# Results formed in place, kept rows loaded during the first expert tiles, and four pieces of work reordered

### Which function is being tuned?

```python
mod = (_silu(L0_c) @ L0_wmod).reshape(8, 6, 1, -1)      # sa, ca, ga, sb, cb, gb; ga and gb kept at least 0.25 from zero
h = _layernorm(x) * (1 + ca) + sa
x = x + ga * attention(h)      # 16 heads of 64, hierarchical: blocks of 16 keys at levels pooled by 1, 2, 4, 8, 16
h = _layernorm(x) * (1 + cb) + sb
scores = softmax(h @ router_w); weights, idx = top_k(scores, 2)      # 8 experts
y = (gelu(h @ w1[e]) * (h @ v1[e])) @ w2[e]                          # 256 -> 704 -> 256, for the two chosen experts
x = x + gb * (sum(weights * y) + bias)
```

### What does the change do?

- At the start GpSimd's fills of tables wait until the first normalisation is done, and VectorE makes the modulation columns before its casts and fills.
- In each batch's first group TensorE makes the first value projection ahead of the transposes of the normalised rows of two batches earlier, and the second one ahead of the routing product. ScalarE's copies follow the same order.
- The tables between the halves no longer wait for the store of the rows after attention; the later part that writes into their tile does.
- At the end the result is formed in place of the lower gathered rows instead of in two buffers used in turn. The kept rows have a place of their own for seven of the eight batches, and all gate rows are loaded at once. Their loads are issued between the row loads of the first 14 tiles; two more come when the tiles' loads and the weights are done, and the last after the first result.

```diff
@@ -246,9 +246,12 @@
         y_high = [f32(big[:, b * TT * D:(b + 1) * TT * D]).rearrange("p (t n) -> p t n", n=D) for b in range(BATCH)]
         assert BATCH * TT * D <= SLOT
         gates = x2[:, 3, 0:TOPK * BATCH * TT].rearrange("p (k b t) -> p k b t", k=TOPK, b=BATCH)
-        xf = [xr[:, :, :], h2[:, :, :]]
-        of = YT[:, 4:8, :].rearrange("p (a b) (c n) -> p a (b c) n", a=2, c=2)
-        frow = hT[:, :, :].rearrange("p n (r d) -> p n r d", r=2)
+        xf = [xr[:, :, :], h2[:, :, :], x_sb[:, :, :]] + [
+            f32(YN_l[:, i:i + 2, :]).rearrange("p a (c n) -> p (a c) n", n=D) for i in (0, 2)] + [
+            hT[:, :, :].rearrange("p a (c n) -> p (a c) n", n=D),
+            work[:, 4 * TT * D:5 * TT * D].rearrange("p (t n) -> p t n", n=D), xr[:, :, :]]
+        scaled = [YT[:, i:i + 2, :].rearrange("p a (c n) -> p (a c) n", n=D) for i in (0, 2, 4, 6)]
+        frow = f32(YN_h[:, :, :]).rearrange("p a (c n) -> p (a c) n", n=D)
 
 
         pA = pb("pA", [P, 2, SEQ])
@@ -456,39 +461,39 @@
                 row = sp.value_load(tabi[0:1, 0, bass.ds(j, 1)], min_val=0, max_val=EXPERTS * CAP)
                 sp.dma_start(xs[:, n, :], xs_dram[bass.ds(row, P), :]).then_inc(s_xs[n], 16)
 
+            def load_kept(b):
+                sp.dma_start(xf[b],
+                             x2_dram[bass.ds(b * SEQ, SEQ), :].rearrange("(t p) d -> p t d", p=P)).then_inc(s_xf[b], 16)
+
             load_rows(0, 0)
             load_rows(1, 1)
-            with sp.Fori(0, RUN // 2 - 1) as pair:
+            for j in range(2, 14):
+                sp.wait_ge(s_tx, j - 1)
+                load_rows(j, j % 2)
+                if j == 3:
+                    sp.wait_ge(s_plan, 1)
+                    sp.wait_ge(s_x2st, 16 * BATCH)
+                    sp.dma_start(frow, rows_dram[:, 4, :].partition_broadcast(P)).then_inc(s_frow, 16)
+                if j > 3 and j % 2:
+                    load_kept((j - 5) // 2)
+            with sp.Fori(7, RUN // 2) as pair:
                 for n in range(2):
-                    sp.wait_ge(s_tx, pair * 2 + (n + 1))
-                    load_rows(pair * 2 + (n + 2), n)
+                    sp.wait_ge(s_tx, pair * 2 + (n - 1))
+                    load_rows(pair * 2 + n, n)
             sp.wait_ge(s_tx, RUN - 2)
             load_rows(RUN - 1, 0)
-
-            sp.wait_ge(s_plan, 1)
-            sp.wait_ge(s_x2st, 16 * BATCH)
-            def load_last(b, n):
-                sp.dma_start(xf[n],
-                             x2_dram[bass.ds(b * SEQ, SEQ), :].rearrange("(t p) d -> p t d", p=P)).then_inc(s_xf[n], 16)
-                sp.dma_start(frow[:, n, 0:1, :],
-                             rows_dram[bass.ds(b, 1), 4:5, :].rearrange("a r n -> (a r) n")
-                             .partition_broadcast(P)).then_inc(s_xf[n], 16)
-
-            def store_last(b, n):
+            load_kept(5)
+            sp.wait_ge(s_wl, 2 * EXPERTS)
+            load_kept(6)
+            for b in range(BATCH):
                 sp.wait_ge(s_f, b + 1)
+                if b == 0:
+                    load_kept(7)
                 sp.dma_start(out[bass.ds(b * SEQ, SEQ), :].rearrange("(t p) d -> p t d", p=P),
-                             of[:, n, :, :]).then_inc(s_out[n], 16)
-
-            load_last(0, 0)
-            load_last(1, 1)
-            with sp.Fori(0, BATCH // 2 - 1) as pair:
-                for n in range(2):
-                    store_last(pair * 2 + n, n)
-                    load_last(pair * 2 + (n + 2), n)
+                             y_low[b]).then_inc(s_out, 16)
             for n in range(2):
-                store_last(BATCH - 2 + n, n)
-            for n in range(2):
-                sp.wait_ge(s_out[n], 8 * BATCH)
+                sp.wait_ge(s_yst[n], 8 * (RUN + 1 - 2 * n))
+            sp.wait_ge(s_out, 16 * BATCH)
 
 
         @block.gpsimd
@@ -505,6 +510,7 @@
                 nc.gpsimd.tensor_tensor(r[:, :], r[:, :], halfneg[:, :], ALU.pow).then_inc(s_rs_, 1)
 
             rstd(0, mv1, rstd1, s_mv1, s_ve1, s_rs1)
+            pool.wait_ge(s_xn, 1)
             nc.gpsimd.memset(zrow[:, :], 0.0).then_inc(s_b0, 1)
             nc.gpsimd.memset(AT[:, :, :, :], 0.0).then_inc(s_b0, 1)
             nc.gpsimd.memset(MG[:, :, :, :], 0.0).then_inc(s_b0, 1)
@@ -806,10 +812,11 @@
                 if head(b):
                     act.wait_ge(s_hp, 8 * b + 8)
                     copy(hC_h[:, :, :], hC[:, :, :], s_hch)
+                if head(b):
+                    evac_v(b, 0, 0)
                 if late(b):
                     h2_copies(b - 2)
                 if head(b):
-                    evac_v(b, 0, 0)
                     both_exps(step, 0)
                     evac_v(b, 0, 1)
                     evac_v(b, 0, 2)
@@ -1138,15 +1145,17 @@
             def group0(b):
                 if head(b):
                     heads_qk(b, 0)
+                if head(b):
+                    heads_v(b, 0, (0,))
                 if late(b):
                     transposed_h2(b - 2)
                 if head(b):
-                    heads_v(b, 0, (0,))
                     scores(b, 0)
+                    heads_v(b, 0, (1,))
                 if late(b):
                     route(b - 2)
                 if head(b):
-                    heads_v(b, 0, (1, 2))
+                    heads_v(b, 0, (2,))
                 if tail(b):
                     products(b - 1, GROUPS - 1)
                 if late(b):
@@ -1326,13 +1335,6 @@
 
             stats1(0)
             normalise1(0)
-            dve.wait_ge(s_cst, 48)
-            v.tensor_copy(ident_r, ident).then_inc(s_mk, 1)
-            v.tensor_copy(masks_r, cst[:, C_M0:C_M0 + 96]).then_inc(s_mk, 1)
-            v.tensor_copy(base[:, TT, :], cst[:, C_CAP:C_CAP + 8]).then_inc(s_ba, 1)
-            v.memset(pM[0:32 + HEADS, :, 0:D], 0.0)
-            v.memset(mx[:, :, :], 0.0).then_inc(s_yn, 8)
-
             dve.wait_ge(s_silu, 1)
             v.tensor_scalar(sil[:, :, :], sil[:, :, :], 1.0, None, ALU.add).then_inc(s_silu, 1)
             dve.wait_ge(s_silu, 2)
@@ -1343,6 +1345,14 @@
             cols = pM[:, 0, 0:2 * KD * BATCH].rearrange("p (n b) -> p n b", b=BATCH)
             v.tensor_copy(modT[:, 0:KD, :], cols[:, 0:KD, :]).then_inc(s_mod, 1)
             v.tensor_scalar(modT[:, KD:2 * KD, :], cols[:, KD:2 * KD, :], 1.0, None, ALU.add).then_inc(s_mod, 1)
+            dve.wait_ge(s_mod, 2)
+            dve.wait_ge(s_cst, 48)
+            v.tensor_copy(ident_r, ident).then_inc(s_mk, 1)
+            v.tensor_copy(masks_r, cst[:, C_M0:C_M0 + 96]).then_inc(s_mk, 1)
+            v.tensor_copy(base[:, TT, :], cst[:, C_CAP:C_CAP + 8]).then_inc(s_ba, 1)
+            v.memset(pM[0:32 + HEADS, :, 0:D], 0.0)
+            v.memset(mx[:, :, :], 0.0).then_inc(s_yn, 8)
+
 
             def exponents(b, g, level):
 
@@ -1681,7 +1691,6 @@
                 dve.wait_ge(s_tab, tab[0])
 
             dve.wait_ge(s_ba, 5 * BATCH + 1)
-            dve.wait_ge(s_x2st, 16 * BATCH)
             dve.wait_ge(s_sla, BATCH)
             count, ntile, shift, cum = (tb8[:, i, :] for i in range(4))
             did(v.tensor_copy(endi, base[:, TT, :]))
@@ -1710,6 +1719,7 @@
             def result_rows():
 
 
+                dve.wait_ge(s_x2st, 16 * BATCH)
                 slots = slotf_all[:, :, :].rearrange("p b n -> p (b n)")
                 N = BATCH * TOPK * TT
                 did(v.tensor_scalar(tb8[:, 4, :], cst[:, C_CAP:C_CAP + 8], float(CAP), None, ALU.add))
@@ -1798,26 +1808,23 @@
             result(RUN - 1, 0, RUN // 2)
 
 
-            def finish(b, n):
+            def finish(b):
 
                 dve.wait_ge(s_ul, b + 1)
                 dve.wait_ge(s_yg[b], 16 * TT)
-                if b >= 2:
-                    dve.wait_ge(s_out[n], 16 * (b // 2))
                 for t in range(TT):
-                    v.scalar_tensor_tensor(of[:, n, t, :], y_high[b][:, t, :], gates[:, 1, b, t:t + 1],
+                    v.scalar_tensor_tensor(y_low[b][:, t, :], y_high[b][:, t, :], gates[:, 1, b, t:t + 1],
                                            y_low[b][:, t, :], ALU.mult, ALU.add).then_inc(s_fb, 1)
                 dve.wait_ge(s_fb, TT * (b + 1))
-                dve.wait_ge(s_xf[n], 32 * (b // 2 + 1))
-                v.tensor_tensor(of[:, n, :, :], of[:, n, :, :],
-                                frow[:, n, 0:1, :].broadcast_to([P, TT, D]), ALU.mult).then_inc(s_fc, 1)
+                v.tensor_tensor(y_low[b], y_low[b], frow[:, b:b + 1, :].broadcast_to([P, TT, D]),
+                                ALU.mult).then_inc(s_fc, 1)
                 dve.wait_ge(s_fc, b + 1)
-                v.tensor_tensor(of[:, n, :, :], of[:, n, :, :], xf[n], ALU.add).then_inc(s_f, 1)
-
-            for n in range(2):
-                dve.wait_ge(s_yst[n], 8 * (RUN + 1 - 2 * n))
+                dve.wait_ge(s_xf[b], 16)
+                v.tensor_tensor(y_low[b], y_low[b], xf[b], ALU.add).then_inc(s_f, 1)
+
+            dve.wait_ge(s_frow, 16)
             for b in range(BATCH):
```

(6 more changed lines are left out.)

### What did one profiled run look like?

How to read it: one execution, slowest core, us unless ns; L and a number is a source line. 1 busy time by engine, 2 the same in 40 slices (tenths; PEclk the granted TensorE clock), 3 DMA queues, 4 the chain that set the end, 5 groups by cost and what they waited for, 6 DMA issues and landing times.

```text
span 1321.1 us, 39601 instructions
## 1 busy us (share of the span) xinstructions
PE 1186.8 (90%) x14527; PEld 1096.3 (83%) x14528; DVE 844.6 (64%) x2298; ACT 441.5 (33%) x802; POOL 600.7 (45%) x714
## 2 busy tenths in 40 slices
PE   5989999999999999999996529999999999999960
PEld 3878888888888888888895529999999999999960
DVE  5677796988877978879787634443443344344447
ACT  2443443344434444344332222222222222222210
POOL 3444365457555563556544050060523515334763
PEclk9989999999999999999997759999999999999985
DMA  4410013030030220310302240131231321313438
GB/s 166 144 32 25 2 42 98 3 105 34 2 121 18 64 75 2 105 34 7 117 2 81 89 146 29 41 107 62 85 105 38 104 88 59 107 40 98 145 107 282
DMA packets 70272, 99.40 MB, mean 75 GB/s; under 512 B 6640, under 2 KB 62464, under 8 KB 68880
## 3 DMA queue, kind: packets, MB, share of 16 engines
q1 hardware_dynamic: 51488, 58.25, 13.8%
q0 software_dynamic: 8448, 30.16, 6.8%
q10 hardware_dynamic: 10224, 9.31, 2.1%
HBM read 60.94 MB, written 36.75 MB: 74 GB/s over the span
## 4 chain that ended last, share of the span: by engine, by line
PE 81%; DVE 6%; POOL 4%; issue 3%; DMA 3%; ACT 2%; SPq 1%; ACTq 0%; POOLq 0%; DVEq 0%
PE pA L968 11%; PE pM L1262 11%; PE pA L1244 10%; PE pA L985 10%; PE pS L1244 10%; PE pM L1099 7%; PE pY L1058 5%; PE pS L990 4%; PE pY L1273 4%; PE pM L1089 1%; DMA hT<-mod_rows 1%; POOL h L574 1%; POOL h L571 1%; PE pM L1224 1%; PE pM L1118 1%
## 5 line engine op out<-in xcount | busy, mean ns | idle before, releaser
L701 ACT ACTIVATE work<-pA 128x512 f32<-128x512 f32 x224 | 132.5, 596 | 243.3 <-PE pA L968 132.9
L968 PE MATMUL pA<-hT_h,big 128*128 128x512 f32 x512 | 170.5, 399 | 2.0 <-ACT work L701 1.1
L704 ACT ACTIVATE hT_h<-pY 128x768 fp32r<-128x768 f32 x71 | 57.6, 811 | 277.9 <-PE pY L1273 277.9
L1262 PE MATMUL pM<-big,hT_h 128*128 x781 | 147.0, 283 | 2.1 <-DVE hT_l L1755 2.0
L1244 PE MATMUL pA<-big,hC_h 128*128 x568 | 145.5, 338 | 1.1 <-DVE hC_l L1750 1.1
L1377 DVE STREAM_TRANSPOSE AT<-sm 32x256 f32<-32x256 f32 x256 | 111.2, 434 | 42.5 <-PE pY L1058 36.4
L1244 PE MATMUL pS<-big,hC_h 128*128 x568 | 137.3, 323 | 0.0
L1262 PEld LDWEIGHTS pM<-big,hT_h 128*128 128x128 f32 x781 | 124.3, 188 | 5.0 <-issue 4.9
L968 PEld LDWEIGHTS pA<-hT_h,big 128*128 128x128 f32 x512 | 96.0, 187 | 27.0 <-ACT work L701 1.9
L1262 PE MATMUL pM<-big,hT_l 128*128 x426 | 116.2, 280 | 0.0
L1755 DVE TENSOR_TENSOR hT_l<-pY,hT_h 128x768 fp32r<-128x768 f32 x71 | 68.0, 957 | 74.7 <-ACT hT_h L704 74.7
(11 more groups left out here) (230 smaller groups left out, 3008.6 us busy)
## 6 DMA issues: line engine op xcount, KB each, us to landing
expert_rows<-zrow SPq DMA_DIRECT2D x8, 1152.0 KB, 6.9
YT<-dispatched_rows SPq DMA_DIRECT2D x71, 128.0 KB, 2.1
expert_rows<-YT ACTq DMA_DIRECT2D x71, 128.0 KB, 1.7
work<-w POOLq DMA_DIRECT2D x6, 1408.0 KB, 7.4
x_sb<-x SPq DMA_DIRECT2D x8, 512.0 KB, 7.3
xr<-x SPq DMA_DIRECT2D x8, 512.0 KB, 7.9
rows<-mod_rows SPq DMA_DIRECT2D x8, 512.0 KB, 9.0
x_after_attention<-x SPq DMA_DIRECT2D x8, 512.0 KB, 3.2
```

The costliest lines, as they stand in the source:

```text
L701: nc.scalar.activation(dst, src, ACT.Copy).then_inc(s_pe, 1)
L704: nc.scalar.activation(dst, src, ACT.Copy).then_inc(s, 1)
L968: last = mm(pA[:, (KD + 7 * g + i) % 2, :], still, moving, start=(k == 0 and m == 0), stop=(k == KD - 1 and m == 2))
L1262: last = mm(pXY[:, 1, 0:D], still, moving, start=(c == 0 and m == 0), stop=(c == FC - 1 and m == 1))
```

### How fast was the old version?

| | us |
|---|---|
| median of 3 executions | 1327.74 |
| lowest and highest | 1321.78, 1339.70 |
| the profiled execution | 1322.84 |
| its span | 1321.1 |
| TensorE (PE) busy | 1186.8 (90%) |
| VectorE (DVE) busy | 844.6 (64%) |
| GpSimd (POOL) busy | 600.7 (45%) |
| ScalarE (ACT) busy | 441.5 (33%) |

### What did the forecast say?

TensorE, busy for 90% of the span, was taken to bound almost all of the kernel. Gains of 3.7 + 7.5 + 3.3 + 6.4 = 21 us gave 1306 us, range 1297 to 1316.

### What happened to the run time?

The edit saved 1.6% of the run time.

| | before | after |
|---|---|---|
| median of 4 executions, us | 1324.76 | 1305.68 |
| lowest and highest, us | 1319.88, 1339.70 | 1301.74, 1306.26 |
| the profiled execution, us | 1322.84 | 1306.26 |
| its span, us | 1321.1 | 1304.5 |

The ratio is 0.9844, with a 95% interval from 0.9811 to 0.9876: the kernel is 19 us, or 1.6%, faster. The spans of the two profiled executions differ by 16.6 us.

A forecast was written before the change was run, and what follows sets the result against it.

The forecast's parts named there:

- the start: Up to TensorE's first product: fills moved from beside VectorE's first normalisation, casts and fills off the path; 3.7 us earlier.
- the batches: Batch loop: a value projection fills TensorE's wait for GpSimd before transposes of normalised rows; six batches give 7.5 us.
- the tables: Between the halves: tables stood 4.4 us behind the attention rows' store; 3.3 us of it gained.
- the end: Finishing work: VectorE starts earlier, waits for no loads or stores, ends near 1311 instead of 1317.6 us; 6.4 us.
- The way to the other side: Expert tiles: kept rows' loads delay the first twelve by some 3 us each; about 1343 us; over 2% slower, chance 0.02.

### Why the forecast total held and one of its steps did not

**The outcome.** The kernel went from 1324.76 to 1305.68 us, a ratio of 0.9844. The largest part is the end: after TensorE's last product the old kernel needed 43.6 us and the new one 37.2. With the old end alone put back, the end took 44.0 us again and the kernel 1313.4 us. What made the end long were VectorE's waits: in the kernel before 6.7 us, and with the old end put back 7.0 us (4.6 for gate rows loaded batch by batch behind the stores, 1.9 for the last stores of expert rows, 0.5 for output stores), against 0.4 in the changed kernel. The rest comes from three smaller pieces, each seen when it alone was put back: the start (3.2 us for the fills), the order of transposes and projections (4.4 us) and the wait ahead of the tables (2.0 us in the medians, 3.1 in its stage of the trace). These medians scatter by some microseconds each, and the executions behind the first and the last of the three overlap those of the changed kernel, so the stages of the traces carry the sizes.

**The sum.** The forecast said 3.7 us for the start, 7.5 for the batches, 3.3 for the tables and 6.4 for the end, 21 us in all, and 1306 us. Over all eight profiled kernels, with each stage put to its old or its new form (and left out where it has neither, as the start with the fills alone put back), the mean gains are 4.2, 4.3, 3.5 and 6.6 us: 18.6 us, close to the 19.1 us between the medians. That the forecast time came out within 1 us was in part luck: it was reckoned from a first median of 1327.74 us, 3 us above the median of the comparison, and this made up for most of the 3.2 us by which the batches fell short.

**The start: right.** The first normalisation, four VectorE operations, was said to take 4.46 us because GpSimd filled tables beside it, and 1.67 us without. It took 1.38 us with the fills moved, and 4.46 us again with the fills alone put back. The Trainium skill, page "SBUF — State Buffer", section "Who interferes with whom", states that VectorE and GpSimd share a port pair, that a VectorE operation in a two-port mode takes it for itself, and that whoever comes first keeps the other out for its whole instruction. The trace agrees with the blocking, and goes beyond one instruction: the first of the four operations took 3.50 us, until GpSimd's five fills were done, though the longest of them takes 2.22 us.

**The batches: the step that failed.** The forecast was that six batches would each give back the whole wait of 1.25 us of TensorE for GpSimd's modulated rows, 7.5 us. The wait did vanish in all six: over all batches TensorE waited 11.3 and 11.0 us for these rows in the two traces of the old order, and 3.7 us in each of the six of the new one, which is the forecast's 7.5 us less. But the batches did not become shorter by as much: 2.4 us in the first pair of traces; over all traces the two in the old order took 735.8 and 738.3 us, and the six in the new order 732.7 us in the mean, 4.3 us less. TensorE's busy time in them is the same in the mean, 690.2 and 690.1 us, so what ate the difference are other waits of TensorE, which the forecast put at nothing. First, unnamed waits of 0.7 to 1.4 us ahead of some stretches of small score products: about 1.05 us a kernel in the old order, 2.7 us in the mean in the new, 1.6 us more. Second, TensorE now waits up to 0.2 us a batch for VectorE's low part of the pooled rows, 1.0 us more in all. Third, waits for VectorE's transposed attention weights were 2.9 us in the kernel before and 3.8 us in the seven others; as the old order put back alone has them too, this growth, 0.4 us in these means, is not the order's, and its cause stays open. In an undisturbed batch 85.8 us became 84.7 to 85.1, about 0.9 us and not 1.25.

Of the unnamed waits, one near 230 us is in seven of the eight traces, in both orders. One near 197 us is in three of the six in the new order: the three in which TensorE's clock was not lowered around that time. In the five others, the two of the old order among them, it stood at 0.50 for about 3.4 us between 189 and 199 us, and the wait is missing. So this wait doesn't tell the orders apart. The third, near 532 us, is in five of the six traces in the new order and in neither of the two in the old one; that it belongs to the new order, and is not chance, two traces of the old order can't show.

**The tables: right.** Of the 4.4 us that VectorE waited for a store ahead of its tables, 3.3 were forecast, since the dispatch of the last batch would then end last. The stage went from 19.1 us (mean of two kernels) to 15.6 (mean of six). The first pair of traces alone would have said 4.3 us.

**The end: right in size, and incomplete in its reason.** The forecast had VectorE, at 4.1 us a batch, and the last gather end together, 6.4 us earlier. So it came: VectorE waited 0.40 us for the last gather, and with its old wait of 2.0 us for the last stores put back, 1.6 us reached the end. What the forecast did not see is where the loads must go. With every batch's place kept, but the gate rows and six batches of kept rows loaded behind the last tile's row load, VectorE waited for none of them, and yet the end took 41.2 us, since it waited 4.1 us for gathers: the store which the gathers wait for was let go 6.2 us after its issue instead of 2.6, and the whole chain of gathers began later.

**The way to the other side did not open.** The forecast's danger, that the added loads would hold up the tiles' rows, cost nothing to be seen: the tiles took 495.2 us before, 495.9 with the old end in the new kernel, and 495.2 to 495.9 with the loads among them.

### What carries over to other kernels?

Where a last stage loads its operands in two places used in turn, ask for what each load queues behind; with a place for each and the loads issued while the engines compute, 7 us of waits went to 0.4 us here. Put such loads well ahead of the store that releases the next chain, not just behind the last other load. When a wait on the busiest engine is to be filled with other work, don't count it whole: here 7.5 us of such waits vanished and 4.3 us came back, since other waits of the same engine grew. And a stage of 700 us scatters by several microseconds between executions, so one pair of traces can't size a gain of 4 us.

### What did the runs show of the hardware beyond expectation?

- VectorE's first operation of the normalisation stayed blocked through several GpSimd fills in a row, 3.50 us, not only through the one that was under way.
- TensorE's granted clock is 0.98 in some batches and 1.00 in others, in the same kernel and with the same work; each of the former has about 1.6 us more of busy time. The 0.98 is a mean: in the changed kernel the clock is 0.50, the lower level (1.2 GHz), from 278.0 to 281.4 us, with TensorE busy throughout and for 7.76 of the 8 us before, and 1.00 from there to the end of that batch. From about 170 to 600 us the eight traces have from one to three such batches of five.
- TensorE waits up to 1.4 us at certain places of its stream with no releaser in the profile, in some executions and not in others. A packet on the queue that the profile calls "instruction" lands shortly ahead: all 15 such waits over 0.5 us between 160 and 640 us in the eight traces ended 1.2 to 1.6 us after the end of one (in the changed kernel one ended at 530.74 us, and TensorE went on at 532.28), while such packets come about 8 us apart there. This points to a late fetch of TensorE's instructions, but no run tested it.
- About 4 MB of loads beside it more than doubled the time from the issue of a 128 KB store to the start of the work that waits for it, from 2.6 to 6.2 us.
